# A decoder with a Mamba block, two attentions and a quantised FFN: order of steps by a plan with handicaps, convolution input read in PSUM, minimum of the sigmoid pass moved to VectorE

### What is the reference?

```python
def _mamba_block(x, ln_g, ln_b, W_in, conv_w, conv_b, W_x, W_dt, b_dt, A_log, Dp, W_out):
    h = (x - mu) * jax.lax.rsqrt(var + LN_EPS) * ln_g + ln_b
    xz = jnp.einsum('bld,ed->ble', h, W_in)
    xi, z = jnp.split(xz, 2, axis=-1)
    xc = jnp.transpose(xi, (0, 2, 1))
    xc = jax.lax.conv_general_dilated(xc, conv_w, window_strides=(1,), padding=[(D_CONV - 1, 0)], feature_group_count=D_INNER, dimension_numbers=('NCH', 'OIH', 'NCH'))
    u = jax.nn.silu(jnp.transpose(xc + conv_b[None, :, None], (0, 2, 1)))
    x_dbl = jnp.einsum('bld,ed->ble', u, W_x)
    ...                                     # dt, B, C; scan over the rows; y
    return x + jnp.einsum('bld,ed->ble', y * jax.nn.silu(z), W_out)

def _L1_ffn_ref(x, w_gate, w_up, w_down):
    x = act_qdq(x)
    up = act_qdq(x @ lpbq_dequant(w_up).T)
    gate = act_qdq(x @ lpbq_dequant(w_gate).T)
    sig = fixed_qdq_u16(jax.nn.sigmoid(gate))     # clip(round(s * 65536), 0, 65535) / 65536
    gate = act_qdq(gate * sig)
    o = act_qdq(gate * up)
    return o @ lpbq_dequant(w_down).T

x = _layernorm(x + _L0_attn_ref(x, ...))          # Mamba block
x = _layernorm(x + _L0_xattn_ref(x, ctx, ...))    # cross attention, 16 heads of 16
x = _layernorm(x + _L0_ffn_ref(x, ...))           # ternary weights
x = _layernorm(x + _L1_attn_ref(x, ...))          # causal attention, 16 heads of 64
x = _layernorm(x + _L1_xattn_ref(ctx, x, ...))    # perceiver attention
x = _layernorm(x + _L1_ffn_ref(x, ...))           # quantised FFN
```

### What does the change do?

- `plan` picks the engine whose next step can start first, and on it the strand with the lowest rank: the start, plus a handicap for this strand and engine, plus 0.0024 times how far the start lies from a timetable (strand's begin, step's time, 191 us for each batch). The estimated costs of many steps are set anew.
- In "front" the normalised input h goes to `m_tmp` instead of `uT`. The four projections of the convolution's input stay in PSUM: ScalarE writes the last tap and the bias from the bank into `uT` (two activations of 128 x 256 for each bank instead of one copy of 128 x 512), and VectorE adds the other three taps, reading the bank, so that a bank is held until its second channel block is through. A channel block waits for its own bank, not for all eight.
- In the sigmoid pass of the quantised FFN the step sm runs on VectorE, just ahead of the product, instead of GpSimd.

```diff
@@ -123,18 +123,18 @@
         return self.sem, 16 * n
 
 
-def plan(strands, n_banks):
-
-
-
-    waits, ready, order, free = {}, {}, {}, {}
+def plan(strands, n_banks, leans, even, period):
+
+
+
+
+    engines = (PE, DVE, SCALAR, POOL, SYNC)
+    by_name = {strand.name: strand for strand in strands}
+    steps_of = {(e, strand.name): [s for s in strand.steps if s.engine == e] for e in engines for strand in strands}
+    at = {queue: 0 for queue, steps in steps_of.items() if steps}
+    left = sum(len(steps_of[queue]) * by_name[queue[1]].batches for queue in at)
+    ready, order, free = {}, {e: [] for e in engines}, {e: 0.0 for e in engines}
     users, place, before = [None] * n_banks, {}, {}
-    by_name = {strand.name: strand for strand in strands}
-    for e in (PE, DVE, SCALAR, POOL, SYNC):
-        order[e], free[e] = [], 0.0
-        waits[e] = [[(b, s) for b in range(strand.batches) for s in strand.steps if s.engine == e] for strand in strands]
-    at = {(e, i): 0 for e in waits for i in range(len(strands))}
-    left = sum(len(w) for e in waits for w in waits[e])
 
     def freed_at(bank):
         if users[bank] is None:
@@ -143,35 +143,43 @@
         return ready.get((of, b, by_name[of].step[mark]), 1e9)
 
     while left:
-        best = None
         bank_free = [freed_at(bank) for bank in range(n_banks)]
-        for (e, i), n in at.items():
-            if n == len(waits[e][i]):
+        can = {}
+        for (e, strand), n in at.items():
+            b, i = divmod(n, len(steps_of[e, strand]))
+            if b == by_name[strand].batches:
                 continue
-            b, s = waits[e][i][n]
-            start, first = free[e], None
+            s, first = steps_of[e, strand][i], None
+            start = free[e]
             for a in s.after:
-                name, back, of = (a.name, a.batches, a.strand) if isinstance(a, Far) else (a, 0, strands[i].name)
+                name, back, of = (a.name, a.batches, a.strand) if isinstance(a, Far) else (a, 0, strand)
                 if 0 <= b - back < by_name[of].batches:
                     start = max(start, ready.get((of, b - back, name), 1e9))
-            if s.psum:
+            if start < 1e9 and s.psum:
                 when, first = min((max(bank_free[f:f + s.psum[0]]), f) for f in range(n_banks + 1 - s.psum[0]))
                 start = max(start, when)
-            if best is None or (start, i) < best[0:2]:
-                best = start, i, e, b, s, first
-        start, i, e, b, s, first = best
-        assert start < 1e9, (strands[i].name, b, s)
-        at[e, i] += 1
+            if start < 1e9:
+                can[e, strand] = start, b, s, first
+        e = min(can, key=lambda queue: can[queue][0])[0]
+
+        def rank(queue):
+            start, b, s, _ = can[queue]
+            lean = leans[queue[1]]
+            return start + lean.handicap.get(e, 0.0) + even * (s.t + lean.begin + b * period - start)
+
+        _, strand = min((queue for queue in can if queue[0] == e), key=rank)
+        start, b, s, first = can[e, strand]
+        at[e, strand] += 1
         left -= 1
         free[e] = start + s.cost
-        key = strands[i].name, b, s.name
+        key = strand, b, s.name
         ready[key] = free[e] + (LANDING if e == SYNC else HANDOVER)
         order[e].append(key)
         if s.psum:
             taken = range(first, first + s.psum[0])
             place[key], before[key] = first, [users[bank] for bank in taken if users[bank]]
             for bank in taken:
-                users[bank] = strands[i].name, b, s.psum[1]
+                users[bank] = strand, b, s.psum[1]
     return order, place, before
 
 
...
@@ -194,9 +202,9 @@
 
     def norm(self, t, tag, after, late=()):
 
-        self.add(t, tag + "a", DVE, 1.5, after, (tag + ".st", tag + ".ag"))
-        self.add(t + 1.8, tag + "b", SCALAR, 0.5, [tag + "a"], (tag + ".l",))
-        self.add(t + 2.4, tag + "c", DVE, 1.5, [tag + "b", *late], (tag + ".r2", tag + ".rv", tag + ".h", tag + ".r"))
+        self.add(t, tag + "a", DVE, 1.7, after, (tag + ".st", tag + ".ag"))
+        self.add(t + 1.8, tag + "b", SCALAR, 0.45, [tag + "a"], (tag + ".l",))
+        self.add(t + 2.4, tag + "c", DVE, 2.5, [tag + "b", *late], (tag + ".r2", tag + ".rv", tag + ".h", tag + ".r"))
 
     def sorted(self):
...
@@ -208,24 +216,24 @@
     add = S.add
     S.norm(1, "ln1", [Far("cross", "xload", 2), Far("scan", ("ub", NS // 2 - 1, 1), 2)])
     add(6, "hT", PE, 0.6, ["ln1c"], psum=(1, "h"))
-    add(7, "h", SCALAR, 0.8, ["hT"])
+    add(7, "h", SCALAR, 1.1, ["hT", Far("front", "dtf", 1)])
     for j in range(NI):
-        add(9 + 1.9 * j, ("in", j), PE, 1.75, ["h"], psum=(1, ("inx", j)))
-        add(10.9 + 1.9 * j, ("inx", j), SCALAR, 0.65, [("in", j)])
+        add(9 + 1.9 * j, ("in", j), PE, 1.75, ["h"], psum=(1, ("conv", 2 * j + 1) if j < NI // 2 else ("inx", j)))
+        add(10.9 + 1.9 * j, ("inx", j), SCALAR, 1.0 if j < NI // 2 else 0.6, [("in", j)])
     for c in range(NI):
-        add(17 + 1.9 * c, ("conv", c), DVE, 2.0, [("inx", NI - 1)], [("conv", c, k) for k in range(3)])
-    add(24.6, "silu", SCALAR, 4.6, [("conv", NI - 1)], ["zs"])
+        add(12 + 1.9 * c, ("conv", c), DVE, 1.5, [("inx", c // 2)], [("conv", c, k) for k in range(1, 3)])
+    add(24.6, "silu", SCALAR, 4.7, [("conv", NI - 1), ("inx", NI - 1)], ["zs"])
     add(28.5, "xp", PE, 1.8, ["silu"], psum=(1, "r1"))
-    add(30.5, "low", DVE, 2.2, ["xp", Far("scan", ("C", NS // 2 - 1), 2)], ["dt_low", "hi", "bc1", "r1", "hi2", "bc2", "r2"])
+    add(30.5, "low", DVE, 4.0, ["xp", Far("scan", ("C", NS // 2 - 1), 2)], ["dt_low", "hi", "bc1", "r1", "hi2", "bc2", "r2"])
     for q in range(2):
-        add(32 + q, ("dt", q), PE, 1.0, ["low"], psum=(1, ("dtb", q)))
-        add(33 + q, ("dtb", q), SCALAR, 0.8, [("dt", q)])
-    add(36, "soft", SCALAR, 3.0, [("dtb", 1), Far("cross", "out", 2)], ["abs", "ex"])
+        add(32 + q, ("dt", q), PE, 0.9, ["low"], psum=(1, ("dtb", q)))
+        add(33 + q, ("dtb", q), SCALAR, 0.95, [("dt", q)])
+    add(36, "soft", SCALAR, 3.3, [("dtb", 1), Far("cross", "out", 2)], ["abs", "ex"])
     add(39, "series", POOL, 8.4, ["soft"], ["se0", "se1", "se2"])
-    add(47, "err", DVE, 2.4, ["series"])
+    add(47, "err", DVE, 1.3, ["series"])
     add(49, "ln", SCALAR, 1.0, ["err"])
-    add(50, "dtf", DVE, 6.9, ["ln"], ["sub", "small", "cp"])
-    add(57, "dtu", POOL, 4.3, ["dtf"], ["y0"])
+    add(50, "dtf", DVE, 6.4, ["ln"], ["sub", "small", "cp"])
+    add(57, "dtu", POOL, 4.5, ["dtf"], ["y0"])
     return S.sorted()
 
...
@@ -462,8 +470,7 @@
                 add(("umx", p, i), DVE)
         if p > 0:
             add(("sr", p - 1), SCALAR, ("sg", p - 1))
-            add(("sm", p - 1), POOL)
-            add(("sx", p - 1), DVE, ("si", p - 1))
+            add(("sx", p - 1), DVE, ("sm", p - 1), ("si", p - 1))
     scale(2)
     scale(3)
     for p in range(NP):
@@ -490,6 +497,17 @@
         add(("final", b), SYNC)
     return steps
 
+Lean = namedtuple("Lean", "begin handicap")
+EVEN, PERIOD = 0.0024, 191
+LEANS = {
+    "perceiver": Lean(371, {PE: 0.25, DVE: -0.08, SCALAR: 0.06, POOL: 4.54}),
+    "causal": Lean(197, {PE: 0.14, DVE: -0.19, SCALAR: 0.03, POOL: 0.17}),
+    "cross": Lean(91, {PE: 0.06, DVE: 0.01, SCALAR: -0.3, POOL: -0.16}),
+    "scan": Lean(0, {PE: 0.1, DVE: 0.25, SCALAR: 0.17, POOL: 4.95}),
+    "front": Lean(-12, {PE: 0.11, DVE: -0.07, SCALAR: -0.14, POOL: 1.9}),
+    "ahead": Lean(3257, {PE: 0.08, DVE: -0.6, SCALAR: -0.1, POOL: 10.08}),
+}
+
 
 def decoder_kernel(nc, I, out):
...
@@ -587,8 +605,7 @@
         a_neg = sb(ph1, "a_neg", [P, NI, NS])
         x_in, zT, uT, dtT, y_sum = ([sb(ph1, f"{n}{i}", shape) for i in range(2)] for n, shape in (
             ("x_in", [P, NT, D]), ("zT", [P, NI, T]), ("uT", [P, NI, T]), ("dtT", [P, NI, T]), ("y_sum", [P, NI, T])))
-        xi_pad = sb(ph1, "xi_pad", [P, NI, KC - 1 + T])
-        m_tmp = xi_pad[:, :, KC - 1:]
+        m_tmp = sb(ph1, "m_tmp", [P, NI, T])[:]
         small = m_tmp.bitcast(I32)
         series = sb(ph1, "series", [P, NI, T])
         dt_low = m_tmp[6 * NS:6 * NS + DR, 2, :]
@@ -685,7 +702,7 @@
         def scale(n):
             return scales[:, n, 2:3], scales[:, n, 3:4]
 
-        order, place, before = plan((X, A, C, S, R, Q), 8)
+        order, place, before = plan((X, A, C, S, R, Q), 8, LEANS, EVEN, PERIOD)
         psum = Psum(place, before, (R, S, C, A, X, Q))
 
...
@@ -810,13 +827,13 @@
                 norm_2(e, g, R, b, of("ln1"), m_norm, xr, lambda i: u[:, ND + i, :], NT)
             elif k == "conv":
                 c = s[1]
-                g.wait_ge(*R.done(b, ("inx", NI - 1)))
-                e.tensor_scalar(u[:, c, :], xi_pad[:, c, 0:T], W["m_conv_w"][:, c, 0:1], W["m_conv_b"][:, c:c + 1],
-                                ALU.mult, ALU.add).then_inc(*R.inc(b, ("conv", c, 0)))
-                for i in range(1, KC):
-                    g.wait_ge(*R.done(b, ("conv", c, i - 1)))
```

(86 more changed lines are left out.)

### Where does the old version spend its time?

One profiled execution on the slowest core, in us unless ns is written; L12 is line 12 of the kernel. 1 busy time (PEld: TensorE's weight loads), 2 busy tenths in 40 slices (PEclk: granted clock), 3 DMA queues, 4 the chain that ended last, 5 costly groups with the idle time before them and its releaser, 6 DMA issues.

```text
span 4209.2 us, 52918 instructions
## 1 busy us (share of the span) xinstructions
PE 3400.5 (81%) x19044; PEld 2453.2 (58%) x19044; DVE 2943.1 (70%) x4495; ACT 2301.3 (55%) x5422; POOL 1935.4 (46%) x1849
## 2 busy tenths in 40 slices
PE   1247788889898988988888888888899898669778
PEld 1135666657566656666666666666666666444337
DVE  4878978786868786768776868887766642214586
ACT  2335565656566655566656665655657455335442
POOL 1465466463554555545446455563446321111930
PEclk7568898989899989999999999988999999879889
DMA  3001111212122112121212111212122222110002
GB/s 111 0 34 59 56 45 45 73 45 73 45 61 78 56 38 65 62 70 58 62 55 63 48 55 56 61 37 68 50 73 63 88 91 60 34 34 1 0 0 73
DMA packets 304309, 225.93 MB, mean 54 GB/s; under 512 B 25856, under 2 KB 298144, under 8 KB 299440
## 3 DMA queue, kind: packets, MB, share of 16 engines
q1 hardware_dynamic: 304048, 222.55, 17.3%
HBM read 209.90 MB, written 12.58 MB: 53 GB/s over the span
## 4 chain that ended last, share of the span: by engine, by line
PE 44%; DVE 25%; POOL 11%; issue 10%; ACT 8%; DMA 1%; SPq 1%; DVEq 0%; POOLq 0%; ACTq 0%
PE banks L990 5%; PE banks L1105 4%; PE banks L1473 4%; PE banks L1463 3%; DVE states L946 3%; PE banks L1440 3%; DVE states L950 3%; DVE states L940 3%; PE banks L1452 3%; PE banks L1436 3%; PE banks L1434 3%; DVE uT L818 2%; PE banks L1083 2%; PE banks L1143 2%; PE banks L1108 2%
## 5 line engine op out<-in xcount | busy, mean ns | idle before, releaser
L1586 POOL TENSOR_SCALAR x_attn<-x_attn,x_stat 128x333 f32<-128x333 f32 x512 | 330.0, 658 | 708.6 <-DVE x_stat L1513 707.8
L946 DVE TENSOR_TENSOR_SCAN states<-decay,states 128x1024 f32<-128x1024 f32 x256 | 603.3, 2377 | 0.0
L975 POOL TENSOR_TENSOR y_sum<-y_sum,states 128x512 f32<-128x512 f32 x256 | 334.1, 1305 | 457.9 <-DVE states L950 457.0
L960 ACT ACTIVATE decay<-dtT,a_neg 128x255 f32<-128x255 f32 x1024 | 438.6, 501 | 141.0 <-DVE states L946 123.8
L1380 POOL TENSOR_SCALAR a_attn<-a_attn,a_stat 128x128 f32<-128x128 f32 (+1 forms) x512 | 281.7, 568 | 253.0 <-DVE a_stat L1243 252.6
L940 DVE TENSOR_TENSOR states<-uT,banks 128x1024 f32<-128x1024 f32 x256 | 308.4, 1213 | 107.3 <-POOL y_sum L977 92.7
L977 POOL TENSOR_TENSOR y_sum<-y_sum,states 128x512 f32<-128x512 f32 x256 | 337.6, 1319 | 20.1
L1463 PE MATMUL banks<-ident,x_attn 128*128 128x128 f32 x1536 | 230.5, 289 | 128.1 <-POOL x_attn L1586 74.5
L1509 DVE TENSOR_REDUCE x_stat<-banks 128x2 f32<-128x666 f32 x256 | 215.5, 842 | 161.9 <-PE banks L1455 159.5
L950 DVE TENSOR_TENSOR states<-states,banks 128x1024 f32<-128x1024 f32 x256 | 302.4, 1207 | 20.1 <-PE banks L927 19.9
L1571 ACT ACTIVATE x_attn<-banks 128x768 f32<-128x768 f32 x256 | 207.3, 810 | 177.3 <-PE banks L1463 175.7
(11 more groups left out here) (282 smaller groups left out, 8211.2 us busy)
## 6 DMA issues: line engine op xcount, KB each, us to landing
cross_w<-w_ternary SPq DMA_DIRECT2D x32, 1024.0 KB, 4.8
x_weight<-p_wq_scaled SPq DMA_DIRECT2D x128, 128.0 KB, 2.5
x_weight<-p_wk SPq DMA_DIRECT2D x128, 128.0 KB, 2.5
x_weight<-p_wv SPq DMA_DIRECT2D x128, 128.0 KB, 2.4
a_weight<-a_wq_scaled SPq DMA_DIRECT2D x128, 128.0 KB, 2.5
a_weight<-a_wk SPq DMA_DIRECT2D x128, 128.0 KB, 2.5
a_weight<-a_wv SPq DMA_DIRECT2D x128, 128.0 KB, 2.3
wo<-a_wo SPq DMA_DIRECT2D x16, 1024.0 KB, 5.8
```

Of the source, the lines that this page charges most:

```text
L946: e.tensor_tensor_scan(f, d, f, 0.0, ALU.mult, ALU.add).then_inc(*S.inc(b, s))
L960: m = e.activation(decay[c // 2][:, c % 2, q, 1:T], dtT[b % 2][:, c, 1:T], ACT.Exp, scale=a_neg[:, c, 2 * n + q:2 * n + q + 1])
L975: e.tensor_tensor(part_of, part_of, state[i][:, :, 0, :], ALU.add).then_inc(*S.inc(b, ("acc", n, i, 0)))
L1586: m = e.tensor_scalar(pr, pr, stat[:, 2, j:j + 1], 1.0, ALU.mult, ALU.mult)
```

### What were the times without the change?

| what | value |
|---|---|
| time, median of 3 (lowest, highest) | 4202.46 us (4200.86, 4207.22) |
| profiled execution: time, span | 4211.04 us, 4209.2 us |
| busy PE, DVE, ACT, POOL | 3400.5, 2943.1, 2301.3, 1935.4 us (81, 70, 55, 46%) |
| granted TensorE clock, mean | 0.897 of full speed |
| chain of waits, by engine | PE 44%, DVE 25%, POOL 11%, issue 10%, ACT 8% |

### What was expected?

It took TensorE, fullest but partly idle through step order, as bounding up to the quantised FFN, and GpSimd in its sigmoid pass. 24 us (sigmoid pass) plus 75 us (order), about 100 us, gave 4104 us, range 4035 to 4170 us.

### Did it help?

New time over old: 0.9567, so faster.

The changed kernel takes 4020.9 us (median of four executions, 4020.2 to 4023.7) against 4202.6 us before (also four): a ratio of 0.9567, 95% interval 0.9551 to 0.9584, or 182 us less.

The account below looks back on a forecast made before the run.

Parts of the forecast that it names:

- The order's term: New order of steps on the engines: saves a seventh of some 530 us of TensorE idle time, 75 us; least certain.
- three long stretches: TensorE idle time ahead of the quantised FFN: 259 us while the pipeline filled and twice 133 us later.
- the forecast's size for it: Convolution: one of four VectorE passes goes, 64 of 0.45 us or 29 us in all, booked only as slack.
- 24 us in the forecast: Sigmoid pass of the quantised FFN: 3.0 us less for each of 8 pieces, wholly on the path.
- The bound: Sigmoid pass: with sm moved, VectorE needs 13.7 us a piece and becomes the limit instead of GpSimd at 16.7 us.
- The other side: Held banks and an order fitted to estimates starve TensorE by 4 us a batch, 64 us: 4242 us; slower, chance 0.07.

### Why the prediction had the sign right and the size wrong

**Main cause.** The 182 us come from two parts. The smaller one is the minimum of the sigmoid pass on VectorE: alone it took the kernel from 4206.7 to 4169.7 us. The larger one, some 145 us, is the order in which the steps of the strands are laid on the engines, by the new rule with its handicaps and its timetable. The changed kernel with handicaps and timetable switched off, its new costs and new convolution kept, took 4174.7 us; with them it takes 4020.9 us. The timetable alone brings 60 us of that (4115.1 us), the handicaps on top another 94 us; without the timetable the handicaps cost 590 us (4765.0 us).

**The order's term was mis-sized by half, and this is the step that failed.** The forecast gave the new order 75 us: a seventh of some 530 us of TensorE idle time in three long stretches (the third left 145 us and not the 133 it took, which changes little). TensorE's busy time it took as given. Ahead of the quantised FFN the span fell by 152 us. Of these, 96 us are idle time (728 to 632 us) and 56 us are busy time for the same 18,080 matmuls (3050 to 2994 us), as the mean granted clock went from 0.90 to 0.92. So the busy term was put at nothing without a reason. The fraction of the idle time was a guess with no row behind it, and that it came within 21 us of the idle time saved is luck. The changed kernel with handicaps and timetable switched off tells how the two terms divide; its time ahead of the FFN (us, busy TensorE, weight loads, VectorE, ScalarE, GpSimd, granted clock, DMA share, GB/s):

```profile
0.00:3777.90 3777.90, 3024.08 (x18080) 2242.70 (x18080) 2554.24 (x4096) 2126.16 (x5299) 1816.96 (x1820) 0.90 0.19 57
```

Against it, handicaps and timetable saved 122 us of idle time (754 to 632 us) and 30 us of busy time (3024 to 2994 us). The other 26 us of busy time had gone with the new convolution and the new costs, whose order left TensorE idle for 25 us more than before, so that nothing was gained. Denser feeding and a higher clock came together in each step, and no run took them apart.

**Two numbers that bore on the size were at hand.** The first is the timetable of 191 us a batch. It was read against 199 us and then not used; 8 us for 15 batches would have been 120 us. The front strand, which that 199 us describes, in fact went to 190.0 us a batch, and the perceiver, the last strand, from 211.1 to 202.5 us, 129 us in 15 batches. It is the last strand that counts. With the new convolution under the old order the front came every 194.1 us and the perceiver every 211.5 us, and the kernel took 4164.5 us; with the timetable alone it was 199.5 and 209.5 us, and 4115.1 us.

The second is the end that `plan` itself simulates, which takes no chip. For the changed kernel's steps and costs that is 3764.0 us with handicaps and timetable off, 3721.6 us with the timetable alone and 3529.0 us with both. On the chip the FFN started at 3777.9, 3720.6 and 3625.9 us. So `plan` promised 235 us and 152 of them came. For the kernel before, with its own costs, it simulates 3685.5 us, 156.5 us above the changed kernel's 3529.0 us, where the chip showed 152.3 us. That it fits so well is partly luck. In the three orders without handicaps that were run with the new convolution, the FFN started between 1 us before and 21 us after the simulated end. In the kernel before it started 93 us after it, and with handicaps 73 to 175 us after it.

**The convolution alone is worth almost nothing, and the forecast's size for it was too small as well.** It booked 29 us of VectorE time, the one pass in four that goes at its median of 0.45 us, and no time on the path. By its mean of 652 ns that pass took 41.7 us. The three passes that stay also got shorter: from a mean of 798 ns to 478 ns. Altogether the convolution's VectorE time went from 194.9 to 91.8 us. Still the kernel with the new convolution under the old order took 4164.5 us against 4169.7 us without it. That it was slack and not time was right under the old order. In the changed kernel little of the slack is left: VectorE's busy time ahead of the FFN fell by only 24 us (2673 to 2649 us), as its other work took some 79 us more in the denser order.

**Slack is worth what the order makes of it, though how much stays open.** The new convolution brought 5 us under the old order. Under the new rule the old convolution took 4272.0 us with the changed kernel's own handicaps, and 4149.7 us with values searched anew for it, against 4020.9 us with the new convolution. So order and convolution do not add: beside the kernel with only the minimum moved (4169.7 us) they gave 5 us and 20 us apart, 149 us together. Whether the old convolution could get nearer with a longer search, or one judged by times on the chip, was not tried; the 129 us between 4149.7 and 4020.9 are therefore not the measured worth of the convolution under a good order, and may hold a good deal that a better search would give back. A part of them lies outside what the search could see: it had brought the simulated end for the old convolution to 3580.8 us, only 52 us above the changed kernel's, while the FFN started at 3755.8 us, 130 us later than there.

**The sigmoid pass was 24 us in the forecast and is 37 us.** The bound was right: VectorE becomes the limit. The term that was mis-sized is sm, the pass with the minimum, on VectorE. It was taken as long as the product, 3.36 us, and took 1.75 us in seven of eight pieces. The rest is small: in the chain of waits, where an instruction counts only until the next one begins, the three maxima take 3.39 us and not 3.64. With 1.68 for sm, 3.37 for the product and 3.35 for its maximum, and the issue gaps, a piece is 11.84 us and not 13.7 us, against 16.7 us before; over 8 pieces that is 39 us. The row for one-input passes with two constants was in the trace of before: L1771, 128 x 3072, 1.82 us in each of eight.

The Trainium skill's page "VectorE: DVE Perf Modes", section "The perf-mode tier table (the rule you actually need)", gives `tensor_scalar` on float32 in SBUF twice the rate of `tensor_tensor`. The trace agrees for `tensor_scalar`, 1.75 us for 3072 elements, beside 3.36 us for the product, a `scalar_tensor_tensor` with two inputs in SBUF.

**The other side did not come.** The forecast feared that banks held through two channel blocks and an order fitted to estimated costs would starve TensorE. Held banks under the old order cost nothing that shows (4164.5 against 4169.7 us), net of the VectorE time that came free with them. The fear of a fitted order was justified in kind: the same handicaps over slightly other steps gave 4272.0 us, 102 us slower than the order of before gives for that work (4169.7 us). It didn't bite because they were used on the steps they were fitted to.

### What carries over to other kernels?

In a kernel of several interleaved strands with fixed order on each engine, price a new order by the cadence of the last strand, and look at TensorE's busy time and granted clock beside the idle time, since all moved here. Where a planner simulates the order, read its end for both kernels before guessing a fraction, and discount what a search has won in it: here 152 of 235 us came. Busy time taken off an engine that isn't the limit is no gain until the order is made anew (here 119 us of it brought 5 us), and a fitted order can be worse than none once the steps change (here 102 us slower): fit it last, and again after each change. A rule that prefers strands by constants needs a term that calls laggards back.

### What did the runs show of the hardware?

The convolution's VectorE passes were slow in places before the change and never after it. With GpSimd idle, three passes of the old convolution took 1.53 us together (kernel before, in order of time; start us, length us):

```profile
50.98 1.53 DVE L818 SCALAR_TENSOR_TENSOR uT<-xi_pad,m_conv_w_sb,uT 128x256 f32<-128x256 f32 x3
```

Beside a run of GpSimd additions with two SBUF inputs they took 4.27 us, 1.4 us each, about the length of one such addition:

```profile
2012.80 1.27 POOL L977 TENSOR_TENSOR y_sum<-y_sum,states 128x512 f32<-128x512 f32 x1
2012.91 4.27 DVE L818 SCALAR_TENSOR_TENSOR uT<-xi_pad,m_conv_w_sb,uT 128x256 f32<-128x256 f32 x3
2014.03 1.45 POOL L975 TENSOR_TENSOR y_sum<-y_sum,states 128x512 f32<-128x512 f32 x1
2015.56 1.33 POOL L977 TENSOR_TENSOR y_sum<-y_sum,states 128x512 f32<-128x512 f32 x1
```

After the change one of the two inputs lies in PSUM, and the longest of the 192 passes took 484 ns where the longest before took 2509. It goes both ways: GpSimd's gq took 2.83 us beside a VectorE maximum of one input and 5.60 us beside the two-input product (kernel after):

```profile
3746.37 3.35 DVE L1781 TENSOR_REDUCE part<-big 128x1 f32<-128x3072 f32 x1
3746.89 2.83 POOL L1865 TENSOR_SCALAR big<-big,scales 128x3072 f32<-128x3072 f32 x1 [5.56 <-ACT big L1814]
...
3754.82 3.36 DVE L1779 SCALAR_TENSOR_TENSOR big<-tmp,big 128x3072 f32<-128x3072 f32 x1
3755.27 5.60 POOL L1865 TENSOR_SCALAR big<-big,scales 128x3072 f32<-128x3072 f32 x1 [5.55 <-ACT big L1814]
```

The 5.60 us are about what was left of the product plus GpSimd's own 2.83 us. A VectorE pass with one input can be held too. The first convolution pass took 1.68 us beside a GpSimd product (kernel before), where it took 0.41 us with GpSimd idle, and the first sm, started while gq ran, took 3.16 us instead of 1.75 us (kernel after):

```profile
2016.97 2.41 POOL L969 TENSOR_TENSOR y_sum<-y_sum,zT 128x1024 f32<-128x1024 f32 x1
2017.86 1.68 DVE L814 TENSOR_SCALAR uT<-xi_pad,m_conv_w_sb,m_conv_b_sb 128x256 f32<-128x256 f32 x1
```

```profile
3738.51 2.82 POOL L1865 TENSOR_SCALAR big<-big,scales 128x3072 f32<-128x3072 f32 x1 [5.81 <-ACT big L1814]
3739.79 3.16 DVE L1777 TENSOR_SCALAR stage<-stage 128x3072 f32<-128x3072 f32 x1
```

The Trainium skill's page "SBUF — State Buffer", section "Who interferes with whom", says that a VectorE instruction with two SBUF inputs contends with a GpSimd instruction that reads SBUF. One with at most one SBUF input doesn't, it says, outside the perf modes that use two ports, and `tensor_scalar` can enter those. The rows above agree: the products and the one-input `tensor_scalar` were held, the maximum (a `tensor_reduce`) and the passes with one input in PSUM were not. How the 320 ns a pass divide between this and other causes was read from the traces only; no run took GpSimd's work away.

GpSimd's own cost for a minimum was the other surprise. The addition of a constant with the minimum over 128 x 3072 took 10.52 to 10.58 us on it in seven of eight pieces and 13.69 us in one, while gq, an addition and a multiplication over the same shape, took 2.83 us beside a VectorE maximum. VectorE needed 1.75 us for a subtraction with the minimum.
